# Reading a tile's rows from PSUM instead of SBUF in the first layer norm of a fused attention and mixture-of-experts kernel

### Which function is being tuned?

```python
x = x + conv_ref(ln_c(x), Wq, Wk, Wv, Wo_w, Wo_b, rel_pos_bias, rel_coords)
t = to_tokens(x)                       # 2048 tokens of 192 channels
t = t + ffn_ref(ln_t(t), gate_w, gate_b, w1, b1, w2, b2)
x = from_tokens(t, x)
```

### Which lines change?

The one instruction L717 takes its first operand from `bank[0]`, where L979 put the transposed tile and where L660 and L663 read it too. Its other operands (`mv`, `rstd`), its output and its waits stay as they are. `bank[0]` is written again by L1042, which waits for `v_xn`.

```diff
@@ -714,8 +714,7 @@
                     dve.wait_ge(g_rs, t.n + 1)
                     if t.after(1):
                         dve.wait_ge(p_xn, t.n)
-                    dve.tensor_scalar(xn[:, :], ytok[:, bass.ds(t.n, 1), :].rearrange("p a c -> p (a c)"),
-                                      mv[:, 0:1], rstd[:, 0:1], ALU.subtract, ALU.mult).then_inc(v_xn, 1)
+                    dve.tensor_scalar(xn[:, :], bank[0][:, 0:C], mv[:, 0:1], rstd[:, 0:1], ALU.subtract, ALU.mult).then_inc(v_xn, 1)
```

### What did one profiled run look like?

The page is one execution under the profiler, slowest core; times in us unless marked ns, Lnnn a source line. Parts: engine busy times, 40 slices in busy tenths (PEclk is TensorE's granted clock), DMA queues, the critical chain, the costliest instruction groups (busy, mean ns, idle before and its releaser), DMA issues.

```text
span 398.3 us, 10289 instructions
## 1 busy us (share of the span) xinstructions
PE 329.4 (83%) x2743; PEld 289.0 (73%) x2744; DVE 243.9 (61%) x958; ACT 182.4 (46%) x447; POOL 156.3 (39%) x201
## 2 busy tenths in 40 slices
PE   2677989888888888968208999999999999999535
PEld 0236878677777777857107999999999999999412
DVE  4434677777777778754524566666656666665245
ACT  1234866666666664552012444444454444444213
POOL 0000456666666676224400243344334334334400
PEclk9989999999999999985557999999999999999955
DMA  6333333332333341000130111111111111111076
GB/s 175 98 99 99 96 95 87 100 104 96 100 99 106 100 125 39 20 22 22 38 111 22 34 48 45 40 50 49 40 41 48 42 31 50 50 31 30 23 253 222
DMA packets 28160, 29.66 MB, mean 74 GB/s; under 512 B 5495, under 2 KB 24304, under 8 KB 28140
## 3 DMA queue, kind: packets, MB, share of 16 engines
q1 hardware_dynamic: 22618, 21.75, 19.0%
q0 software_dynamic: 3312, 6.33, 4.7%
q10 hardware_dynamic: 2210, 1.34, 1.3%
HBM read 20.58 MB, written 9.28 MB: 75 GB/s over the span
## 4 chain that ended last, share of the span: by engine, by line
PE 42%; DMA 3%; DVE 3%; issue 1%; SPq 1%; ACT 1%; POOL 0%; POOLq 0%
PE up_ps L916 17%; PE bank L916 16%; PE up_ps L1120 6%; DVE prob L903 2%; DMA w2s<-made 2%; PE bank L1099 1%; PE bank L1100 1%; DMA routed<-xpad 1%; SPq L292 1%; DMA made<-row,dest 1%; DMA row<-routed 0%; SPq L293 0%; PE bank L1165 0%; SPq L388 0%; ACT pT L584 0%
## 5 line engine op out<-in xcount | busy, mean ns | idle before, releaser
L459 POOL DMA_INDIRECT made<-row,dest x37 | 36.8, 995 | 97.8 <-DVE row L872 97.8
L916 PE MATMUL bank<-w2s,split 128*128 x444 | 71.9, 311 | 1.4 <-DVE split L863 1.4
L916 PEld LDWEIGHTS bank<-w2s,split 128*128 128x128 f32 x444 | 64.2, 189 | 1.6 <-issue 1.6
L863 DVE TENSOR_TENSOR split<-up_ps,split 128x384 fp32r<-128x384 f32 x74 | 37.8, 553 | 41.8 <-ACT split L591 41.8
L584 ACT ACTIVATE pT<-up_ps 128x768 f32<-128x768 f32 x37 | 30.1, 813 | 43.1 <-PE up_ps L916 43.1
L425 POOL DMA_INDIRECT routed<-row,slot x32 | 32.9, 1027 | 39.2 <-issue 39.2
L916 PE MATMUL up_ps<-w1h,split 128*128 x148 | 41.8, 364 | 1.5 <-DVE split L858 1.5
L591 ACT ACTIVATE split<-up_ps 128x384 fp32r<-128x384 f32 x74 | 32.4, 490 | 11.3 <-PE up_ps L1120 11.3
L598 ACT ACTIVATE prob<-bank 128x192 f32<-128x192 f32 x37 | 12.3, 332 | 43.5 <-PE bank L916 23.0
L400 POOL TENSOR_SCALAR veps<-mv 128x1 f32<-128x1 f32 x32 | 7.2, 226 | 60.8 <-DVE mv L668 45.8
L1120 PE MATMUL up_ps<-cst,pT 128*128 128x128 f32 x222 | 30.4, 273 | 0.7 <-ACT pT L584 0.7
(11 more groups left out here) (160 smaller groups left out, 750.4 us busy)
## 6 DMA issues: line engine op xcount, KB each, us to landing
row<-routed SPq DMA_DIRECT2D x37, 97.0 KB
raw<-in_w SPq DMA_DIRECT2D x12, 288.0 KB, 3.5
w2s<-made SPq DMA_DIRECT2D x8, 384.0 KB, 6.8
raw<-in_w SPq DMA_DIRECT2D x6, 384.0 KB, 3.4
raw<-in_w SPq DMA_DIRECT2D x12, 192.0 KB, 3.3
arena<-in_coords SPq DMA_DIRECT2D x8, 256.0 KB, 3.5
xin<-in_x SPq DMA_DIRECT2D x16, 96.0 KB, 2.0
out<-arena SPq DMA_DIRECT2D x4, 192.0 KB, 4.1
```

The source lines that it names most:

```text
L459: pool.indirect_dma_start(out=made[:, :], out_offset=bass.IndirectOffsetOnAxis(ap=dest[par][:, :], axis=0), in_=yrow[par][:, 0:C], in_offs ...
L863: dve.tensor_tensor(hTl[:, 3 * n:3 * n + 3, :], up_ps[:, 2 + n, 0:3 * P].rearrange("p (a b) -> p a b", a=3), hTh[:, 3 * n:3 * n + 3, :].bi ...
L916: return pe.matmul(o, a, b_, start=start, stop=stop)
```

### How fast was the old version?

| what | value |
|---|---|
| device time, median of 3 runs | 404.14 us |
| the three runs | 404.14, 405.18, 400.15 us |
| the profiled execution's own time | 400.11 us |
| its span, first to last instruction | 398.3 us |
| PE busy | 329.4 us (83%) |
| PE weight loads busy | 289.0 us (73%) |
| DVE busy | 243.9 us (61%) |
| ACT busy | 182.4 us (46%) |
| POOL busy | 156.3 us (39%) |
| mean granted TensorE clock | 0.922 of full |

### What did the forecast say?

PE was taken to set the time, waiting at L1042 for L717. Gains of 1.6 us (slots 1 to 3) and 4.0 (4 to 12), less 0.1, make 5.5: 402.1 - 5.5 = 396.6 us; 8-in-10 range 391.5 to 401.

### What happened to the run time?

Change in run time: -0.71%.

| what | before | changed |
|---|---|---|
| device time, median (20 runs each) | 400.40 us | 397.14 us |
| ratio, with its 95% interval | | 0.9929 [0.9906, 0.9951] |
| the profiled execution's span | 398.3 us | 399.1 us |
| start of L1042 in slot 0 | 37.19 us | 39.76 us |
| slots 0 to 13, from L1042 to L1042 | 123.81 us | 120.87 us |

The change makes the kernel 0.7% faster (2.8 us by the ratio). The ratio leaves out the executions that are over 1.5% above the fastest of their kernel, among them one of the changed kernel that took 1084.67 us and the profiled one, which took 400.95 us.

The account below looks back on a forecast made before the run.

Parts of the forecast that it names:

- The cause of L717's length: On DVE, L717 waits, once begun, for POOL to finish L416; input from PSUM instead of SBUF removes this.
- Case C: Rival, chance 0.05: L717 still waits for POOL and pays for PSUM reads, 0.5 to 1.6 us, about 401.1 us.
- The instruction by itself: L717 on DVE with its input in PSUM takes 0.40 us, between 0.35 and 0.50.
- the choice costs PE nothing: In the 12 contended slots v_xn comes at 101.67, before PE can start L1042 at 102.01.
- no wait of PE at L1042: Sign, with L717 at 0.35 to 0.50 us in all 16 rows, that the first step is right.
- So I take L725 to wait too: DVE's L725, both inputs in SBUF, now meets L416, waits, and ends at about 102.8, where it ended before.
- Case A: Rival, chance 0.27: L725 on DVE does not wait for POOL, and PE gains 8.5 us, 391.6 us.
- Slots 1, 2 and 3, 1.6 us: PE gains all its lost time at L1042 there: 1.15 us idle and 3 x 0.16, so 1.6 us.
- Slots 4 to 12 are nine ... 5 x 0.50 + 4 x 0.38 = 4.0 us: Five slots gain 0.50 us through L956's wait for DVE, four gain 0.38 at the counting matmuls: 4.0 us.
- POOL's circle: L416, L725 to L734, scatters, L400 and L402 twice, L412: L675 up to 0.1 us late a slot, taken as 0.
- Case B: Rival, chance 0.12: POOL's circle takes up 2.7 us, 2.8 stay, 397.3 us; sign: longer wait ahead of L675 for rstd2.
- the 8.5 us that L1042 lost: PE's loss before L1042 over slots 1 to 12: 6.6 us idle plus 1.9 hidden in L1034's modelled end.

Follow-up runs that it names:

- the two orders with the longest waits of PE: Against the changed kernel: row-number block L724 to L733 early and scatters ahead of L412 and L416, 414.60 us; that block later, behind L755, 444.38 us.

### Why was the prediction right and where it was wrong?

The forecast was 396.6 us and 397.14 came. That it is so near is partly luck: I put the median of before at 402.1 and it is 400.40, and the gain at 5.5 us and it is 2.8 (by the ratio) to 3.3 (by the medians). The two errors nearly cancel. (The times of the rivals stand against the profiled execution's 400.1, not against 402.1, so they are to be compared by their gains.) Step by step:

- *The cause of L717's length*, POOL's L416, with the input in PSUM as the way out: right. Case C (0.05) is out, as L717 is under 0.8 us in all slots.
- *"The instruction by itself", 0.40 us, between 0.35 and 0.50*: 0.468 measured, in the range. But that "the choice costs PE nothing" did not come true. In slots 5 to 13 L1033 now follows the end of L710 by 0.06 to 0.10 us, where it was 0.41 to 0.53 in six of these nine slots before, and L1041 begins 0.06 us behind the end of L717, 0.34 to 0.38 us behind L1033 instead of the 0.22 of the earlier trace rows. So PE still waits for L717 there, 0.2 us a slot in the list above, and the sign "no wait of PE at L1042" is met only in part.
- *"So I take L725 to wait too"*: right, L724 ends 0.02 us behind L416. Case A (0.27) is out. The Trainium skill, in "SBUF — State Buffer", section "Who interferes with whom", says that a DVE instruction with two SBUF inputs contends with a GpSimd instruction that reads SBUF, and that copies, casts and tensor_scalar can do so in their two-port mode. The runs agree for three of these: up to 1.11 us for the product L724, 1.88 for the copy of two elements, 1.68 for the tensor_scalar L675. No run here shows a cast that waits.
- *Slots 1, 2 and 3, 1.6 us*: 1.57 measured.
- *"Slots 4 to 12 are nine ... 5 x 0.50 + 4 x 0.38 = 4.0 us"*: this step failed. They gave 1.9, and slot 13 took 0.5 back. The terms were waits of DVE and PE on one another in one slot, each read rightly. But I had not asked what the slot's period is made of. "POOL's circle" was costed at "up to 0.1 us late a slot ... taken as 0, because L675's queue on DVE has about as much slack"; but the idle time in that queue, 0.45 us ahead of L660, was itself the wait for the scatter. The circle was closed before the change and a turn of it was 9.90 us, the slot's own length. The change took 0.14 us of it away, and PE could not gain more.
- *Case B (0.12)* named the right circle, and at 2.8 us the right rest, but as something that the change would bring about, through L400. Its sign, that L675 waits longer for rstd2, did not come: in slots 4 to 11 the idle time ahead of L675 is as before, 0.27 to 0.29 us in one kind of slot and none in the other. What I should have asked of the circle is whether it bound already. It took the 2.6 us by which the forecast for these slots was too high, and most of the 8.5 us that L1042 lost stays locked behind it.

What is shown: with the row numbers spread the change is worth 7.0 us, near the 8.5 that L1042 had lost, so something in their old place held the rest back; the raw transposes are held by standing behind the scores, and not by themselves. That this something is the circle is read from the traces, where its parts hold no slack; no run opens the circle and leaves DVE's and PE's queues as they were. What is left open: why the semaphores of the scores, and of the attention output, wait for the scatter. The two L425 read and write nothing that these matmuls do. Not tried, either, was to put `slot_e` in PSUM, so that L724 would not wait for L416; by L724's own times it would shorten the circle by what L724 loses, 0.5 to 0.8 us in most slots (an estimate).

The version with the spread row numbers and the change is the fastest of all, 394.52 us, 1.65% below the kernel before by the ratio.

### What carries over to other kernels?

In a kernel with a steady period, follow each circle through the engines and look in each of its parts for slack, that is, idle time that is not a wait for the step before, ahead of pricing any wait: a circle without slack is as long as the period, and a wait that the profile shows on the busiest engine gives back only as much as that circle gets shorter. An idle time that ends well after the end of the instruction named as its releaser is a sign of a link which the program does not show; look at what ends just ahead of it in each slot. And where DVE works on small tensors in SBUF beside a long GpSimd instruction, small copies and products can stall as long as large ones (L724, of 12 elements a row, up to 1.11 us), so place them where GpSimd waits.

### What did the hardware show that I had not expected?

- The semaphore of the 24 score matmuls (of 32 rows each) came 0.74 us after the first of them, but where an indirect DMA was being issued by GpSimd, only 0.46 to 0.64 us after that issue had ended, before and changed (up to 0.83 with the raw transposes first). The other group of 24, the attention output (of 128 rows), was held too, nine times out of nine with the scatters ahead of L412. The smaller groups, of one to 16 matmuls, were late only when queued behind one of these: the transposes issued right ahead of the scores had their semaphore 0.37 to 0.40 us after their start with the issue under way.
- Out of PSUM, a tensor_scalar with two scalars per row took 468 ns for 128x192 elements, out of SBUF 379 ns, and a tensor_tensor out of PSUM 360 ns. L710's 0.36 us, the nearest row ahead of the run, was not the right guide for it.
- A copy of 128x2 elements took 1.88 us beside two GpSimd instructions on end, eleven times its 0.17 us; a MAX8 in the same stretch took its usual 0.17.
- The granted clock from 41.8 to 151.9 us, 1.00 before and after, fell to 0.92 and 0.86 in the two orders with the longest waits of PE (1.63 and 3.8 us). At the lower level the 16 matmuls of the q and k projections took 3.62 us instead of 1.91, so the time lost there is more than the waits.
